# Value products of an attention layer issued two groups at a time, at every second item

## The edit

The value groups of the first seven pairs are placed at item `first + (g | 1)` and no longer at `first + g`: groups 0 and 1 both at `first + 1`, groups 2 and 3 at `first + 3`, and so on. As `first` is odd, they stand behind the score products of the even items from the pair's second on, and the odd items have none. The last pair keeps its two groups at each of four items, and the place of the turn and of the accumulator's copy behind group 7 is the same.

```diff
         first = PER_HEAD * (2 * pair + 1) + 1
         for g in range(GROUPS):
 
-            at = first + (g if pair < PAIRS - 1 else g // 2)
+            at = first + (g | 1 if pair < PAIRS - 1 else g // 2)
             products.setdefault(at, []).append(("pv", pair, g))
         turns[first + GROUPS] = ("turn", pair)
```

## What the kernel has to compute

```python
def _L0_attn_a_ref(x, Wq, bq, Wk, bk, Wv, bv, Wp, bp):
    b, l, d = x.shape                      # 1, 2048, 128; H = 16, HD = 8
    q = _rope(to_heads(x @ Wq + bq))
    k = _rope(to_heads(x @ Wk + bk))
    v = to_heads(x @ Wv + bv)
    scores = jnp.einsum('bhic,bhjc->bhij', q, k) / np.sqrt(HD)
    attn = jax.nn.softmax(scores, axis=-1)
    out = jnp.einsum('bhij,bhjc->bhic', attn, v)
    out = out.transpose(0, 2, 1, 3).reshape(b, l, d)
    return out @ Wp + bp
```

## Baseline

| | before |
|---|---|
| median of 3 runs | 172.68 us (172.39 to 173.08) |
| profiled execution | 172.0 us |
| span of its slowest core | 170.2 us |
| TensorE (PE) busy | 152.6 us, 90% |
| VectorE (DVE) busy | 126.8 us, 75% |
| ScalarE (ACT) busy | 116.8 us, 69% |
| share of the chain that ended last | PE 52%, DVE 15%, ACT 14%, POOL 7% |
| value products, L1371, on that chain | 17% |
| score products, L1354 | 10% |
| max products, L1318 | 9% |
| 75 to 90 us: busy PE, DVE, ACT | 14.75, 13.91, 12.96 us |
| granted TensorE clock, 30 to 138 us | 1.00 |

### Profiler output for the unedited kernel

The page is one execution under the profiler, slowest core; times in us unless marked ns, Lnnn a source line. Parts: engine busy times, 40 slices in busy tenths (PEclk is TensorE's granted clock), DMA queues, the critical chain, the costliest instruction groups (busy, mean ns, idle before and its releaser), DMA issues.

```text
span 170.2 us, 3626 instructions; the slowest of 8 cores (168.8 to 170.2 us)
## 1 busy us (share of the span) xinstructions
PE 152.6 (90%) x1333; PEld 71.0 (42%) x1333; DVE 126.8 (75%) x228; ACT 116.8 (69%) x246; POOL 60.2 (35%) x136
## 2 busy tenths in 40 slices
PE   7989787879999999999999999998978999968982
PEld 2355564222433343343333333332333844647551
DVE  6859957898888888979988799891025458999632
ACT  3468784479988997988989989899738335240160
POOL 8547959822443165266534722101100011210000
PEclk9999999999999999999999999999999987999999
DMA  4996025445434453122112200000000000000001
GB/s 147 242 317 235 9 67 150 88 60 71 72 48 72 68 131 121 14 27 23 12 15 23 27 2 0 4 2 0 4 0 0 4 0 0 0 0 0 4 0 31
DMA packets 5652, 8.90 MB, mean 52 GB/s; under 512 B 1966, under 2 KB 3136, under 8 KB 5632
## 3 DMA queue, kind: packets, MB, share of 16 engines
q1 hardware_dynamic: 3636, 7.09, 16.1%
q0 software_dynamic: 1568, 1.38, 7.2%
q10 hardware_dynamic: 432, 0.20, 0.5%
HBM read 5.59 MB, written 0.33 MB: 35 GB/s over the span
## 4 chain that ended last, share of the span: by engine, by line
PE 52%; DVE 15%; ACT 14%; POOL 7%; issue 5%; DMA 4%; SPq 1%; DVEq 0%; ACTq 0%
PE psum L1371 17%; PE psum L1354 10%; PE psum L1318 9%; ACT probs L719 6%; DMA x<-in_x 4%; ACT L581 2%; PE psum L1336 2%; PE psum L1380 2%; POOL kst L371 2%; PE psum L1445 1%; DVE probs L1056 1%; DVE probs L1072 1%; POOL k_parts L452 1%; DVE probs L1075 1%; DVE probs L1057 1%
## 5 line engine op out<-in xcount | busy, mean ns | idle before, releaser
L934 DVE TENSOR_REDUCE mpart<-psum 128x1 f32<-128x1024 f32 x64 | 75.8, 1218 | 6.9 <-PE psum L1318 6.5
L719 ACT ACTIVATE probs<-psum 128x512 f32<-128x512 f32 x128 | 69.6, 596 | 8.9 <-PE psum L1354 6.4
L1371 PE MATMUL psum<-probs,v 128*32 128x256 f32 x512 | 40.0, 390 | 0.0
L1354 PE MATMUL psum<-qmx,kst 50*128 50x256 bf16 x256 | 25.0, 270 | 1.4 <-ACT probs L719 0.5
L1318 PE MATMUL psum<-kst,qst 50*128 50x512 bf16 x128 | 24.6, 386 | 0.3 <-ACT kst L624 0.2
L371 POOL DMA_DIRECT2D kst<-k_parts x42 | 24.4, 589 | 0.6 <-DMA kst<-k_parts 0.3
L503 POOL CAST nmax_p<-nmax 128x4 bf16<-128x4 f32 x16 | 3.2, 200 | 46.5 <-DVE nmax L941 46.5
L1318 PEld LDWEIGHTS psum<-kst,qst 50*128 50x128 bf16 x128 | 6.1, 93 | 25.2 <-issue 22.3
L1371 PEld LDWEIGHTS psum<-probs,v 128*32 128x32 f32 x512 | 10.8, 108 | 12.4 <-issue 10.7
L1354 PEld LDWEIGHTS psum<-qmx,kst 50*128 50x128 bf16 x256 | 9.7, 93 | 12.1 <-ACT probs L719 6.3
L581 ACT ACT_TABLE_LOAD x8 | 10.3, 1283 | 2.2 <-issue 2.1
(11 more groups left out here) (206 smaller groups left out, 209.6 us busy)
## 6 DMA issues: line engine op xcount, KB each, us to landing
probs<-in_trig SPq DMA_DIRECT2D x4, 512.0 KB, 9.6
x<-in_x SPq DMA_DIRECT2D x4, 256.0 KB, 4.8
w_late<-in_w_late SPq DMA_DIRECT2D x1, 832.0 KB, 5.5
kst<-k_parts POOLq DMA_DIRECT2D x14, 48.0 KB, 2.7
kst<-k_parts SPq DMA_DIRECT2D x14, 48.0 KB
kst<-k_parts POOLq DMA_DIRECT2D x14, 32.0 KB, 2.7
kst<-k_parts SPq DMA_DIRECT2D x14, 32.0 KB
qst<-q_scratch SPq DMA_DIRECT2D x2, 168.0 KB
```

The lines of the kernel that those rows point to most:

```text
L719: act.activation(probs[:, (h // 2) % 2, h % 2, KT_ITEM * g:KT_ITEM * (g + 1), :].rearrange("p t n -> p (t n)"), bank(n % SLOTS), ACT.Exp, ...
L934: dve.tensor_reduce(mpart[:, h % 2, r % QT, r // QT:r // QT + 1], max_banks(i), AX_X, ALU.max).then_inc(max_taken, 1)
L1354: last = pe.matmul(bank((first + half) % SLOTS)[:, k * OWN:(k + 1) * OWN], kst[a:b, h, t * P:(t + 1) * P], qmx[a:b, h % 2, :], start=True, ...
L1371: last = pe.matmul(acc_strips(pair)[STRIP * s:STRIP * (s + 1), :], v32[:, t, 2 * pair + e, :], probs[:, pair % 2, e, t, :], start=(it == 0 ...
```

## Expected

The prediction took TensorE to set the pace between about 45 and 118 us. The exposed ring loop added 28 x 0.41 = 11.5 us, turns returned up to 5.1, net 6.4, a little taken off: 178.6 us, range 174.8 to 181.4.

## On the chip

The kernel now needs 5.3% more time.

The changed kernel takes 181.6 us (181.28 to 181.9), against 172.53 us for the kernel before in the same session: a ratio of 1.0526, 95% interval 1.0491 to 1.0561, so 9.1 us slower. The profiled execution took 181.28 us; its slowest core has a span of 179.5 us (170.2 before). The prediction was 178.6 us with a range to 181.4: the direction and the main mechanism came out as forecast, the time lies 0.2 us above the range.

A forecast was written before the change was run, and what follows sets the result against it.

The forecast's parts named there:

- the main mechanism: In the new order the three-slot ring's wait leaves TensorE idle and ScalarE dry in turn: 11.5 us more.
- two adjacent groups: Value groups on TensorE: two side by side take 1.00 us instead of 2 x 0.57, saving 0.14 us, 28 times.
- the loop of 1.15 us: Scores wait for the item before's first exponential; hidden under 1.17 us before, then two items take 2.75 instead of 2.34.
- the turn of the output: At each turn, 0.73 us beyond an item falls under the loop; up to 7 x 0.73 = 5.1 us return.
- The sum: Over the kernel: 11.5 us more from the loop, up to 5.1 returned at the turns, net 6.4 us slower.
- A further 0.5 us: A little taken off the net 6.4 us, since the first pairs have other waits too.
- the ring's wait might stay hidden: Other side: exponentials run far enough ahead, TensorE keeps 3.9 us, time 168.8 us; faster by over 0.5% given 0.08.
- VectorE is close behind: Between about 45 and 118 us, VectorE with one reduction an item is close behind TensorE's 1.17 us an item.

## Review

### Why the prediction missed its range though its main mechanism held

The main cause of the 9.1 us is the PSUM ring of three slots between TensorE's score products and ScalarE's exponentials. A score product fills two slots, so it can't start before the first exponential of the item before is done: 0.59 us of exponential, 0.14 of hand-over and about 0.4 until the new scores let ScalarE begin, 1.13 to 1.15 us from one score product to the next. With a value group at every item TensorE had up to 1.17 us of work in that time and the loop was all but hidden. With two groups at every second item the steps hold 0.6 and 1.6 us of work: the short one takes the loop's time with TensorE idle, the long one leaves ScalarE dry. With a fourth slot (in kernels that do half of the max work, to free the bank) the changed order is the faster one, 166.19 against 168.57 us; with three slots, at nearly full clock, it is the slower one by 9.8 us. In the full kernel, moving the max product of every second item into the short step, by order alone, gave back 3.2 of the 9.1 us.

Point by point:

- That two adjacent groups take 1.00 us instead of 1.14: right. The chain after shows 1.00 each time, and with four slots a pair is 0.52 us shorter for four of them.
- That the loop of 1.15 us comes out of hiding and two plain items take 2.75 instead of 2.34 us: right, 2.72 against 2.33. The two stretches with a fold (the product that brings a head's maxima into its queries) grew a little less, by 0.30 and 0.34 us.
- That the turn of the output, which cost 0.73 us over an item, would vanish under the loop and return up to 7 x 0.73 = 5.1 us: this is the step that failed. The stretch with the turn takes 3.21 us and not 2.75, so it grew by 0.21 us over its 3.00 of before, where the forecast made it 0.32 shorter (0.41 more for the loop, 0.73 less for the turn). The turn's transposes and its wait for the accumulator's copy did vanish, but the turn also takes a slot of the ring. Of three slots it holds one, and the score product behind it then waits for the item's second exponential and no longer for the first, an exponential later, which made the stretch 0.49 us longer than a plain one. Before, a value group of 0.57 us and a max product of 0.32 stood between turn and scores and hid that. With the turn written to a bank of its own (again with half of the max work) the stretch took 2.71 us and undisturbed cores were 3 us faster. Also, only six turns lie in the changed stretch: the seventh stands where the last pair's groups begin, whose order is as before.
- The sum: a pair was forecast 0.91 us longer (four times 0.41 less 0.73) and is 1.24 us longer. The turn was 0.53 us too low, the two stretches with a fold together 0.18 too high, so part of the turn's error was cancelled by luck. A further 0.5 us had been taken off without a row behind it. Over the kernel the misses are 3.2 us too little at six turns, 0.3 for a seventh that was counted and did not change, and 1.3 too much at the folds: with them the sum's 6.4 us become about 8.6, of the 9.1 measured. The rest is not traced.
- That the ring's wait might stay hidden and the kernel gain 3.9 us: this is what happens with one slot more, not with three.
- That VectorE is close behind but does not set the time: right. With its reductions cut from 75.8 to 43.9 us, a pair of heads took 10.88 and 12.10 us in the two orders, where the full kernels have 10.88 and 12.12.

### What to carry to other kernels

Where a small ring couples two engines at nearly equal pace, evenly spaced work on one side hides the ring's round trip; add up the work between each two consecutive uses of the ring, not the average, and compare each with the round trip. Count every item that takes a slot: something that is cheap in time can push the next wait one item further. Batching that saves time on one engine pays only if the ring holds enough ahead to bridge the batch.

### What the runs showed of the hardware

- Half a max product costs TensorE nearly as much as a whole one. The whole one is two matmuls of 512 columns on rows 0 to 49 and 64 to 113. Ahead of a fold they hold 0.32 us of the chain in the kernel before (99.97 to 100.30), and the first of them alone holds as much with three slots (L1317 is the max product and L1335 the fold in that kernel), and with four.

```profile
98.75 0.32 PE psum L1317
99.07 0.21 PE psum L1335
```

Where the ring doesn't hold the scores back, max and score product together take 0.54 us of the chain with the one matmul (four slots) and the same with the two (101.63 to 102.17 in the kernel before). (That the kernel with half the max work, three slots and the order of before took 172.38 us, level with the 172.62 of the whole, is no proof by itself, as the ring also held it.) The Trainium skill, on its page "TensorEngine Tiling (Array Packing)", section "Key Properties", says that different tiles can load weights and multiply in parallel; the trace agrees, the second matmul of the two was nearly free (0.32 us with it and without).
- Less TensorE work didn't spare the clock: with half the max products left out and three slots, changed order, each of four executions had a core at a mean clock of 0.92 to 0.95, while the changed kernel with all its work had none under 0.987 in its four. Why these cores lost the clock stays open.
